# Attention of a transformer layer: other grouping of values, side scores, projection and output turn on TensorE, with the normed tokens kept in memory

### Which function is being tuned?

```python
xn = layernorm(x)
# attention: 8 heads, each of two half heads of width 32; 4 x 8 = 32 pairs of half heads
q, k, v = xn @ wq.T, xn @ wk.T, xn @ wv.T
scores = einsum('bhqd,bhkd->bhqk', q, k) / sqrt(32)        # 16 half heads
attn = softmax(scores + causal)
attn = attn[:, :8] - attn[:, 8:] * lmbda
out = einsum('bhqk,bhkd->bhqd', attn, v)                   # then an rms norm by groups, and @ wo.T
# experts: top 4 of 16 by a router, silu(xn @ we1) * (xn @ we3) @ we2, weighted; and one shared expert
x = x + attention(xn) + 4/5 * experts(xn) + 1/5 * shared(xn)
```

### What was edited?

The change rewrites the order of TensorE's work in a pair's step, and what hangs on it:

- The side scores come in groups: up to two before the two scores of a column, up to two behind them, and up to two behind the quarter of the projection. All use the two banks of `ps_x` by turns; before, eight of them used four banks, two of which were those of the scores.
- The values come in six groups: columns 0, 1, 2 and 3 each after the next column's scores, columns 4 and 5 together in step column 6, columns 6 and 7 together in step column 7. Both banks of a value product follow each other without a side score between them. The probabilities of columns 4 to 7 are packed in halves of the four buffers.
- The projection of pair n+3 is cut in quarters, one in each of columns 4 to 7, in place of one part in column 6 and two at the end.
- The maxima are turned in column 6 in place of after the last score.
- The output is turned in `ps_o` in place of `ps_x`, after the first scores of the next pair, and VectorE combines it after two side maxima.
- ScalarE and VectorE read the first half of the projection in columns 5 and 6, in place of at the end of the step.
- The normed tokens are written to memory in the first stage and loaded from there for the scatter to the experts; before, x was loaded and normed again on GpSimd. The turned tokens are written by ScalarE and VectorE to their place; before, they went through a buffer and a DMA. GpSimd's scatters and its clearing DMAs stand at other places of the step.

```diff
@@ -50,14 +50,10 @@
 NPART = len(PARTS)
-SIDE = {0: (0, 1, 0, 0), 1: (1, 1, 2, 1), 2: (1, 1, 1, 1), 3: (1, 1, 1, 1), 4: (1, 1, 2, 2), 5: (1, 1, 0, 1),
-        6: (1, 0, 0, 0)}
-
-
-WIDE_FROM = sum(sum(SIDE.get(c, ())) for c in range(QB // 2))
-WIDE_TO = WIDE_FROM + 8
-BANK = [(m - WIDE_FROM) % 4 if WIDE_FROM <= m < WIDE_TO else m % 2 for m in range(NPART)]
-PROJECT_AT = 6
+SIDE = {0: (0, 2, 1), 1: (0, 1, 0), 2: (2, 2, 0), 3: (2, 2, 0), 4: (2, 0, 2), 5: (2, 0, 2), 6: (2, 0, 2)}
+VALUES = {1: (0,), 2: (1,), 3: (2,), 4: (3,), 6: (4, 5), 7: (6, 7)}
+PROJECT = {4: (0, 0), 5: (0, 1), 6: (1, 0), 7: (1, 1)}
+LOW_AT = NPART - 4
 NB = 3
...
@@ -168,15 +165,10 @@
     @block.sync
     def _(sp):
         def group(g, p, loads=True):
+            sp.wait_ge(xn_done, g + 1)
             if loads:
-
-                sp.wait_ge(xn_done, g + 1)
-                sp.dma_start(x_in[:, p], x_tiles[bass.ds(g + 2, 1)].rearrange("g p t d -> (g p) t d")
-                             ).then_inc(x_loaded[p], 16)
-
-            sp.wait_ge(lo_done, g + 1)
-            sp.dma_start(xT[:, :, :, bass.ds(g * GRP, GRP)].bitcast(F32), turned[:, p].bitcast(F32)
-                         ).then_inc(kept[p], 16)
+                sp.dma_start(x_in[:, p], x_tiles[g + 2]).then_inc(x_loaded[p], 16)
+            sp.dma_start(xn_tiles[g], xn[:, p]).then_inc(xn_saved[p], 16)
         for g in range(2):
             sp.dma_start(x_in[:, g], x_tiles[g]).then_inc(x_loaded[g], 16)
...
@@ -218,8 +210,9 @@
             dve.wait_ge(std_done, g + 1)
             nc.vector.reciprocal(mean_std[:, g * GT:(g + 1) * GT, 1], std[:, g * GT:(g + 1) * GT]).then_inc(rstd_done, 1)
             dve.wait_ge(rstd_done, g + 1)
-            if not (isinstance(g, int) and g < 2):
+            if g >= 2:
                 dve.wait_ge(xt_in_psum, g - 1)
+                dve.wait_ge(xn_saved[p], 16 * (g // 2))
             for t in range(GT):
                 last = nc.vector.tensor_scalar(xn[:, p, t, :], x_in[:, p, t, :],
                                                mean_std[:, g * GT + t, 0:1],
...
@@ -228,7 +221,8 @@
         def low_part(g, p):
             dve.wait_ge(hi_done, g + 1)
-            nc.vector.tensor_tensor(turned[:, p, 1], ps_t[p][:], turned[:, p, 0].bitcast(F32), ALU.subtract
+            nc.vector.tensor_tensor(xT[:, 1, :, g * GRP:(g + 1) * GRP], ps_t[p][:],
+                                    xT[:, 0, :, g * GRP:(g + 1) * GRP].bitcast(F32), ALU.subtract
                                     ).then_inc(lo_done, 1)
         def router_out(g):
...
@@ -276,9 +270,7 @@
         def high_part(g, p):
             act.wait_ge(xt_in_psum, g + 1)
-            if not isinstance(g, int) or g >= 2:
-                act.wait_ge(kept[p], 16 * (g // 2))
-            nc.scalar.activation(turned[:, p, 0], ps_t[p][:], ACT.Copy).then_inc(hi_done, 1)
+            nc.scalar.activation(xT[:, 0, :, g * GRP:(g + 1) * GRP], ps_t[p][:], ACT.Copy).then_inc(hi_done, 1)
         def values_out(g):
             act.wait_ge(v_in_psum, g + 1)
...
@@ -576,13 +567,23 @@
     def bank_of(n, m):
-        return m % 4 if isinstance(n, int) and n == 0 else BANK[m]
+        return m % 4 if n == 0 else m % 2
     def part_bank(n, m):
         bank = bank_of(n, m)
-        if bank >= 2 and isinstance(n, int) and n == 0:
+        if bank >= 2:
             return ps_o[:, (bank - 2) * GRP:(bank - 1) * GRP]
-        return ps_x[:, bank * GRP:(bank + 1) * GRP] if bank < 2 else ps_s[bank - 2][:, 0:GRP]
+        return ps_x[:, bank * GRP:(bank + 1) * GRP]
+
+    def probs_at(c, h):
+
+        if c < QB // 2:
+            return (2 * c + h) % NP, c * P, S
+        return (c // 2 - 2) * 2 + h, c * P - GRP * (c % 2), S - GRP * (c % 2)
+
+    def probs_free(n, c):
+
+        return QB * n + {0: -2, 1: 0, 2: 1, 3: 2, 4: 3, 5: 3, 6: 4, 7: 4}[c]
     def had_bank(n, m):
...
@@ -712,10 +713,10 @@
         def cut_diagonal(n, c, h):
-            at = (2 * c + h) % NP
+            at, q0, _ = probs_at(c, h)
             pool.wait_ge(exped, NSTEP * n + 2 * c + h + 1)
             pool.sem_inc(exp_seen, 1)
-            pool.affine_select(out=probs[:, at, c * P:(c + 1) * P], in_=probs[:, at, c * P:(c + 1) * P],
+            pool.affine_select(out=probs[:, at, q0:q0 + P], in_=probs[:, at, q0:q0 + P],
                                compare_op=ALU.is_ge, fill=0.0, base=0, pattern=[[1, P]], channel_multiplier=-1
                                ).then_inc(cut, 1)
...
@@ -729,20 +730,14 @@
             pool.wait_ge(o_free[p], (n // NB) * 16 + 16)
             pool.tensor_tensor(o_pair[:, p], o_a[:], o_b[:], ALU.add).then_inc(o_done, 1)
-        def finish_token(n, p):
+        def take_rows(n, p):
             pool.wait_ge(token_loaded[p], (n // NB) * 16 + 16)
-            pool.tensor_copy(token_norm[:, p], mean_std[:, bass.ds(n, 1), :].rearrange("p t s -> p (t s)")
-                             ).then_inc(norm_ready, 1)
             pool.tensor_copy(token_rows[:, p], rows[:, bass.ds(n * TOP_K, TOP_K)]).then_inc(token_ready, 1)
-            pool.wait_ge(norm_ready, n + 1)
-            pool.sem_inc(token_seen, 1)
-            pool.tensor_scalar(token[:, p], token[:, p], token_norm[:, p, 0:1], token_norm[:, p, 1:2],
-                               ALU.subtract, ALU.mult).then_inc(token_ready, 1)
         def scatter_token(n, p, k):
             if k == 0:
-                pool.wait_ge(token_ready, 2 * n + 2)
+                pool.wait_ge(token_ready, n + 1)
                 pool.sem_inc(token_seen, 1)
             pool.indirect_dma_start(
                 out=slots, out_offset=bass.IndirectOffsetOnAxis(ap=token_rows[:, p, k:k + 1].bitcast(U32), axis=0),
...
@@ -753,22 +748,23 @@
                 out=slots, out_offset=bass.IndirectOffsetOnAxis(ap=rows[:, NSEL + e:NSEL + e + 1].bitcast(U32), axis=0),
                 in_=blank[:], in_offset=None).then_inc(padded, 16)
-        def step(n, p, adds=True, splits=True, stages=True, clears=()):
+        def step(n, p, adds=True, splits=True, stages=True):
+            take_rows(n, p)
             for c in range(QB):
                 for h in range(2):
                     cut_diagonal(n, c, h)
-                if c == 3:
-                    finish_token(n, p)
-                if c >= QB - TOP_K:
-                    scatter_token(n, p, c - (QB - TOP_K))
+                if c < 2:
+                    scatter_token(n, p, c)
                 if c == 1 and adds:
                     add_heads(n - 1, (p - 1) % NB)
                 if c == 2 and splits:
                     split_weights(n + 3)
                 if c == 4 and stages:
                     stage_values(n + 2, (p + 2) % NB)
-            for e in clears:
-                clear_rest(e)
+                if c == 5 and n % 2 == 1:
+                    clear_rest(n // 2)
+            for k in range(2, TOP_K):
+                scatter_token(n, p, k)
         split_weights(1)
         split_weights(2)
...
@@ -787,10 +782,9 @@
         def project(n, half, chunks=range(DC)):
             pe.wait_ge(w_split, n + 1)
-            if chunks[0] == 0 and (not isinstance(n, int) or n >= NB):
-
-                last_part = max(m for m in range(NPART) if BANK[m] == 2 + half)
-                pe.wait_ge(side_max, NPART * (n - 2) + last_part + 1)
+            if chunks[0] == 0 and n >= NB:
+
+                pe.wait_ge(exped, NSTEP * (n - NB) + 2 * (QB // 2 - 1) + half + 1)
             for c in chunks:
                 for i, (w, xt) in enumerate(((w_hi, xT_hi), (w_lo, xT_hi), (w_hi, xT_lo))):
                     last = nc.tensor.matmul(projection(n, half), w[:, c, :],
...
@@ -804,11 +798,9 @@
             h, i, k0, k1 = PARTS[m]
             if m == 0:
                 pe.wait_ge(stacked, 192 * (n + 1))
-
-                if isinstance(n, int) and n == 1:
-                    pe.wait_ge(max_turned, 1)
-                elif not isinstance(n, int) or n > 1:
-                    pe.wait_ge(ob_done, n - 1)
+            if m == 1:
+
+                wait(pe, max_turned, n)
             before = had_bank(n, m)
             if before >= 0:
                 pe.wait_ge(side_max, NPART * n + before + 1)
...
@@ -841,36 +833,29 @@
                 q0 = q1
             last.then_inc(scored, 1)
-        def value(n, p, c, bank):
-
-
-            q0, q1 = max(c * P, bank * GRP), (bank + 1) * GRP
-            if c == 0 and bank == 0:
+        def value(n, p, c):
+
+            if c == 0:
                 pe.wait_ge(v_staged, n + 1)
-                wait(pe, o_copied, n)
-            if q1 <= q0:
-                return
-            if q0 == c * P:
-                pe.wait_ge(cut, NSTEP * n + 2 * c + 2)
-            for h in range(2):
-                last = nc.tensor.matmul(ps_o[h * 64:(h + 1) * 64, q0:q1], v_ones[:, p, c, :],
-                                        probs[:, (2 * c + h) % NP, q0:q1], start=(c == 0),
-                                        stop=(c * P + P >= q1))
-            if bank == 1:
-                last.then_inc(pv_done, 1)
```

(113 more changed lines are left out.)

### What does the profiler show before the change?

The page is one execution under the profiler, slowest core; times in us unless marked ns, Lnnn a source line. Parts: engine busy times, 40 slices in busy tenths (PEclk is TensorE's granted clock), DMA queues, the critical chain, the costliest instruction groups (busy, mean ns, idle before and its releaser), DMA issues. The chain is left out here.

```text
span 1403.9 us, 22717 instructions
## 1 busy us (share of the span) xinstructions
PE 1256.4 (89%) x6756; PEld 808.4 (58%) x6756; DVE 879.1 (63%) x2312; ACT 612.0 (44%) x1061; POOL 534.7 (38%) x993
## 2 busy tenths in 40 slices
PE   5537999999999999999999999893899999999994
PEld 4424454454454454544544544441798999888884
DVE  7675666666666666666666666544455555478875
ACT  3203444444444444343444444345466566444441
POOL 0011444544544544534444444553000000277775
PEclk9857999999999999999999999986899999999997
DMA  7516335345344344354353353367354555346663
GB/s 224 208 26 158 87 98 134 86 106 128 88 112 119 91 112 115 95 120 103 98 124 99 95 134 84 110 211 232 113 169 155 188 175 173 122 160 226 219 230 102
DMA packets 155781, 190.55 MB, mean 136 GB/s; under 512 B 50192, under 2 KB 111120, under 8 KB 154640
## 3 DMA queue, kind: packets, MB, share of 16 engines
q1 hardware_dynamic: 142608, 153.44, 39.8%
q0 software_dynamic: 13056, 35.67, 7.8%
HBM read 73.43 MB, written 56.62 MB: 93 GB/s over the span
## 5 line engine op out<-in xcount | busy, mean ns | idle before, releaser
L936 ACT ACTIVATE probs<-ps_s 128x512 f32<-128x512 f32 (+7 forms) x512 | 308.8, 649 | 404.8 <-PE ps_s L839 367.1
L856 PE MATMUL ps_o<-probs,v_ones 128*64 128x512 f32 (+3 forms) x1536 | 333.9, 514 | 6.0 <-POOL probs L718 6.0
L985 DVE CUSTOM_DVE_ANT_0 masked_part<-ps_x,mask 128x384 bf16<-128x384 f32 (+2 forms) x442 | 219.1, 497 | 150.8 <-PE ps_x L815 142.2
L718 POOL TENSOR_SCALAR_AFFINE_SELECT probs<-probs 128x128 f32<-128x128 f32 x512 | 147.8, 293 | 405.5 <-ACT probs L936 400.2
L815 PE MATMUL ps_x<-stack 96*128 96x512 f32 (+1 forms) x632 | 239.3, 398 | 17.6 <-DVE o_b L1016 12.9
L815 PEld LDWEIGHTS ps_x<-stack 96*128 96x128 f32 x632 | 115.1, 190 | 233.2 <-DVE part_max L985 139.4
L1203 POOL DMA_INDIRECT picked<-slot_results,rows x128 | 133.3, 1041 | 297.4 <-DMA slot_results<-ys 254.4
L839 PE MATMUL ps_s<-stack 97*128 97x512 f32 (+3 forms) x768 | 237.2, 372 | 5.0 <-issue 2.2
L839 PEld LDWEIGHTS ps_s<-stack 97*128 97x128 f32 x768 | 132.3, 193 | 57.9 <-issue 20.9
L988 DVE TENSOR_REDUCE part_max<-ps_x 128x1 f32<-128x512 f32 x190 | 131.1, 690 | 51.1 <-PE ps_x L815 51.1
L747 POOL DMA_INDIRECT slot_tokens<-token,token_rows x128 | 129.5, 1012 | 49.2 <-issue 48.8
(11 more groups left out here) (192 smaller groups left out, 2131.9 us busy)
## 6 DMA issues: line engine op xcount, KB each, us to landing
stack<-qk_hi SPq DMA_DIRECT2D x256, 128.0 KB
xs<-slot_tokens SPq DMA_DIRECT2D x72, 256.0 KB, 2.9
slot_results<-ys SPq DMA_DIRECT2D x72, 256.0 KB, 2.0
stack<-qk_lo SPq DMA_DIRECT2D x128, 128.0 KB
xT<-turned SPq DMA_DIRECT2D x8, 1024.0 KB, 5.3
tokens_turned<-xT SPq DMA_DIRECT2D x32, 256.0 KB, 2.7
xg<-tokens_turned SPq DMA_DIRECT2D x8, 1024.0 KB, 7.1
x_in<-in_L_attn_x SPq DMA_DIRECT2D x8, 512.0 KB, 5.3
```

What stands on the lines that cost most here:

```text
L718: pool.affine_select(out=probs[:, at, c * P:(c + 1) * P], in_=probs[:, at, c * P:(c + 1) * P], compare_op=ALU.is_ge, fill=0.0, base=0, pat ...
L856: last = nc.tensor.matmul(ps_o[h * 64:(h + 1) * 64, q0:q1], v_ones[:, p, c, :], probs[:, (2 * c + h) % NP, q0:q1], start=(c == 0), stop=(c ...
L936: nc.scalar.activation(probs[:, s % NP, c * P:S], ps_s[h][:, c * P:S], ACT.Exp, scale=SCALE).then_inc(exped, 1)
L985: nc.vector.tensor_tensor_reduce(masked_part[:, m % 4, 0:width], part, mask[:, GRP - width:GRP], 1.0, -3e38, ALU.add, ALU.max, out).then_i ...
```

### How long did it take before?

| what | value |
|---|---|
| time, median of 3 runs | 1404.77 us (1404.41 to 1407.04) |
| the profiled execution: time, span | 1405.63 us, 1403.9 us |
| granted TensorE clock, mean | 0.956 |
| busy in the span: PE / DVE / ACT / POOL | 1256.4 / 879.1 / 612.0 / 534.7 us |
| 200 to 500 us (attention): PE / DVE / ACT / POOL busy, clock | 293.34 / 193.59 / 129.56 / 137.94 us of 300, 1.00 |
| 60 to 90 us (routing): PE busy | 1.00 us of 30 |
| 940 to 1404 us (feed-forward): PE busy | 406.98 us of 464 |
| maximum of a side score: full 128x512 (L988) / masked at the diagonal (L985), mean | 690 ns x190 / 497 ns x442 |
| exponential (L936), mean | 649 ns x512 |
| copy of a pair's output (L1003) / read of half a projection (L974), mean | 1224 ns / 685 ns |
| scaling of a token tile on GpSimd (L740), mean | 1223 ns |

### What happened to the run time?

New time over old: 0.9767, so faster.

The kernel after takes 1372.26 us (median of 4 runs, 1368.58 to 1375.44) against 1404.74 us for the kernel before: a ratio of 0.9767, 95% interval 0.9751 to 0.9782, or 32.5 us less.

A forecast was written before the change was run, and what follows sets the result against it. TensorE's fixed order was taken to bound the attention: 22.2 us unhindered plus 3.2 us of waits make 25.4 us a pair against 25.98, 18 us less over 30 pairs, first stage and last pairs under 3 us; 1388 us, range 1366 to 1410.

The forecast's parts named there:

- the end of the step: From a pair's first scores to the next side score: 1.0 us of 1.96 us removed, turn and combine moved behind next first scores.
- an unhindered time of 22.2 us a pair: TensorE's products of one pair, each counted at its unhindered start-to-start distance: some 22.2 us of the 25.98 us.
- the waits were to fall from 3.8 to 3.2 us: TensorE's waits per pair: about 3.8 us before, 3.2 us summed for the changed order, so 25.4 us a pair.
- the strongest way to the other side: Two banks replace four: side scores wait 1 us more per pair, VectorE behind in columns 5 and 6, 1417 us; slower 0.27.
- The wait of the first scores for the placed maxima: Maxima turned in column 6 need about 2.5 us, the work there gives only 1.75: 0.7 us of wait per pair.
- Where columns 5 and 6 meet: Side scores meeting between columns 5 and 6 with no value between: about 1 us of added wait per pair.
- In columns 2 and 3: Side scores in columns 2 and 3 of a pair's step: about 0.3 us of added wait each.
- what side scores in a row cost: Two side scores in a row on two banks: about 1.3 us of VectorE, little lost behind values or a projection quarter.
- the first stage and the last pairs: Outside the 30 pairs counted, in the first stage and last pairs: under 3 us.

### Why was the prediction right in direction and half the size?

The forecast was 1388 us, 16.8 less than before; measured were 1372.3 us, 32.5 less. A pair of half heads, from one turn of its maxima on TensorE to the next, was forecast at 25.4 us and takes 25.10, where it took 25.98.

**The main cause.** The kernel is faster because the value products of a pair stand in six unbroken groups in place of twelve. Each change from the other products to the 64-column value products and back costs TensorE 0.24 to 0.3 us beyond the columns streamed. Cutting four groups in two in the kernel after, by a side score put between their halves, took the time from 1372.3 back to 1405.8 us and a pair from 25.1 to 26.25 us. That is 0.29 us for each group, or 0.24 when a new wait of 0.2 us a pair for VectorE is taken off. The six groups saved are worth 1.4 to 1.8 us a pair. The new order of everything else takes 0.6 to 0.9 us of that back, the gain at the end of the step already counted. What stays is 0.9 us a pair, 27.9 us over 31 distances, of the 33.8 us of span. With value weights of 128 columns, which have nearly none of this cost, the new order was slower than the old, 1555.0 against 1530.2 us, though such products also last longer and hide more behind them.

**The step that failed: an unhindered time of 22.2 us a pair, taken as the same before and after.** It was summed from the start-to-start distances of the old trace. There four value products of 512 columns took 1.01 us, and I read that as 0.25 us a product. It is 0.85 us for four products and 0.16 us for the group: eight in a row take 1.86 us. So the values came down from 9.55 to 8.62 us a pair where the forecast had no change at all, and the rest of a group's cost went from the pieces around it. The columns and 0.30 us a group make 22.0 us before and 20.2 after. The old trace already had what was needed: the groups of 384, 256 and 128 columns (0.80, 0.58 and 0.37 us) lie on one line whose constant is 0.16 us. The Trainium skill ("TensorEngine Tiling (Array Packing)", Key Properties) states that changing the tiling mode drains TensorE. The traces are in line with it where 64-column and 128-column products follow each other: some 0.3 us a group, and 0.02 to 0.13 us for groups with side scores behind them when all are 128 wide. Whether the 0.3 us is a drain, a weight load that nothing hides, or both, these runs do not part.

**Second: the waits were to fall from 3.8 to 3.2 us.** What is left beyond columns and groups rose from 4.0 to 4.9 us, or from 4.7 to 5.3 at 0.24 us a group. It is a remainder and holds more than waits, but waits that the trace names rose too: in a pair TensorE's products stood 0.44 us for VectorE's combine before, and 0.46 us for the placed maxima and 0.67 us for a side maximum after. The sign of this step was wrong, and the strongest way to the other side that the prediction named, side scores waiting some 1 us more a pair than counted, did in part happen. The step was off by 1.2 to 1.5 us a pair, and the groups, put at nothing, by 1.4 to 1.8 the other way. That a pair came out within 0.3 us of the forecast is therefore luck: two errors nearly cancelled. The single terms are mixed. The wait of the first scores for the placed maxima was put at 0.7 us and is 0.46. Where columns 5 and 6 meet, 1 us was forecast and 0.67 us is idle. In columns 2 and 3, at 0.3 us each, the starts of the trace show about 0.5 and 0.7 us beyond the columns and the group's share.

**Right: the end of the step.** The forecast had about 1.0 us go there. The four first scores and what held them took 1.96 us to the next start before and 1.04 after. This part is no mere ornament: with the output turned ahead of the first scores again, and the rest as after, a pair takes 27.1 us and the kernel 1438.2 us, with 1.74 us of TensorE waiting for VectorE's copy. There the projection, spread over the step, no longer fills that time. But the 0.9 us is not the net gain, since the waits that came with the new order outweigh it. And without it, the kernel before with its side scores in twos and eight groups got to 1386.4 us, more than half of the way.

**In part right: what side scores in a row cost.** The forecast put two in a row at about 1.3 us of VectorE and counted little lost where they stand in twos. In the trace two maxima 512 wide take 1.31 us and narrower ones less. It did not say that the grouping of the values and the placing of the side scores hang together, and they do. With the groups of the old kernel joined and the side scores left up to three and four in a row, its time rose to 1426.9 us, although the values themselves took 0.6 us a pair less. With the same joined groups and the side scores in twos it fell to 1386.4 us.

**Small terms.** The forecast's own sum was 18 us for the pairs and under 3 us for the first stage and the last pairs; 1388 us is 16.8 less than before, about the pairs' part alone. Ahead of the first pair 1.3 us went; but the last step alone gave 3.6 us, at a granted clock of 1.00 where it was 0.84 (1.2 GHz in part of the stretch, by the two levels). Why the clock stayed up was not tested. GpSimd's busy time fell from 534.7 to 488.8 us; no run isolates what that or the new way of the normed tokens gave, and no wait on the path of the pairs named that work. The kernel with four groups cut in two kept all of it and took as long as the kernel before.

### What carries over to other kernels?

Before you count a group of products, fit its start-to-start time to its columns over several lengths: the constant is a cost of the group, and how often the order of work starts a group is then a term of the sum. Where products of narrow and of full-width weights alternate on TensorE, keep each kind together, but check which engine takes the results of the other kind: two outputs in a row per pair of banks went well here, three or four did not. Work moved away from the end of a step has to be replaced there by something that does not wait.

### What did the runs show of the hardware that I had not expected?

A change to 64-column float32 products and back costs 0.24 to 0.3 us a group: 0.16 us from its start to the next start, the remainder in the pieces around it. Part of that stands ahead of the group: in the kernel before, a side score 512 wide takes 0.43 us to the start of a value group (426.90 to 427.33) and 0.23 us to the start of a score (426.27 to 426.50).

With the same number of products and of streamed columns, value weights of 128 columns in place of 64 took a product of 512 columns from 0.21 to 0.43 us, and eight of 512 and 384 columns from 1.66 to 3.00 us. The narrow products of the two half heads, one on output partitions 0 to 63 and one on 64 to 127, thus go through in half the time of as many wide ones. In the records of the kernel before they start in twos, 6 to 7 ns apart, and the wide ones of 512 columns one by one, 0.43 us apart. The Trainium skill ("TensorEngine Tiling (Array Packing)", Key Properties) has different tiles run their products in parallel, and this is in line with it. It also means that the narrow form, for all its 0.3 us a group, is the better by far: 1372.3 against 1555.0 us.
